# Row maxima of an attention layer: the causal mask added on VectorE instead of TensorE

**Profiler page.** The page is one execution under the profiler, slowest core; times in us unless marked ns, Lnnn a source line. Parts: engine busy times, 40 slices in busy tenths (PEclk is TensorE's granted clock), DMA queues, the critical chain, the costliest instruction groups (busy, mean ns, idle before and its releaser), DMA issues.

```text
span 87.1 us, 1390 instructions; the slowest of 8 cores (85.4 to 87.1 us)
## 1 busy us (share of the span) xinstructions
PE 76.2 (87%) x492; PEld 56.2 (65%) x492; DVE 70.4 (81%) x154; ACT 52.5 (60%) x91; POOL 34.4 (40%) x47
## 2 busy tenths in 40 slices
PE   3993989999699998999999998999999999999300
PEld 1350979999478766673356446854888879999300
DVE  4636892889977999999999966779999979981990
ACT  5014652415999999999759558864894309218130
POOL 7940169510026599999696000000599000000000
PEclk9999999999999999999999999999999999999995
DMA  1989989999999999999400000000000000000003
GB/s 11 249 117 314 351 233 358 327 350 357 324 342 297 373 349 326 341 356 300 194 0 0 0 0 0 0 0 0 8 0 0 0 0 0 8 0 0 0 0 120
DMA packets 2742, 13.08 MB, mean 150 GB/s; under 512 B 304, under 2 KB 816, under 8 KB 1712
## 3 DMA queue, kind: packets, MB, share of 16 engines
q1 hardware_dynamic: 2592, 12.86, 47.0%
q10 hardware_dynamic: 144, 0.13, 0.4%
HBM read 12.73 MB, written 0.26 MB: 149 GB/s over the span
## 4 chain that ended last, share of the span: by engine, by line
PE 61%; DVE 20%; DMA 6%; ACT 5%; issue 3%; SPq 1%; DVEq 0%
PE ps L1041 17%; PE ps L925 7%; PE ps L802 7%; DMA x<-x 6%; PE ps L949 6%; PE ps L1057 5%; DVE mx L641 4%; PE ps L797 4%; PE ps L895 4%; PE ps L971 3%; PE ps L845 2%; PE ps L1000 2%; PE ps L935 2%; DVE kT L614 1%; PE ps L903 1%
## 5 line engine op out<-in xcount | busy, mean ns | idle before, releaser
L374 POOL TENSOR_TENSOR gul<-gu_raw,guh 128x256 fp32r<-128x256 f32 x24 | 19.0, 828 | 10.5 <-ACT guh L420 8.5
L641 DVE TENSOR_REDUCE mx<-ps 128x1 f32<-128x512 f32 (+3 forms) x24 | 13.1, 593 | 1.4 <-PE ps L903 1.3
L486 ACT ACTIVATE probs<-ps 128x384 f32<-128x384 f32 (+1 forms) x24 | 11.6, 533 | 2.1 <-PE ps L925 1.0
L383 POOL TENSOR_TENSOR wdl<-wd_raw,wdh 128x256 fp32r<-128x256 f32 x4 | 5.4, 1369 | 14.7 <-DVE gate_scale L729 14.7
L925 PE MATMUL ps<-qT,kT 128*128 128x256 f32 (+2 forms) x32 | 10.8, 390 | 0.2 <-ACT qT L480 0.2
L895 PE MATMUL ps<-kT,qT 128*128 128x512 f32 (+2 forms) x24 | 9.0, 397 | 0.7 <-ACT qT L434 0.7
L845 PE MATMUL ps<-warm 128*128 128x512 bf16 x23 | 8.0, 500 | 1.3 <-POOL warm L336 1.3
L925 PEld LDWEIGHTS ps<-qT,kT 128*128 128x128 f32 x32 | 5.4, 190 | 3.6 <-ACT probs L486 2.3
L1041 PE MATMUL ps<-gul,x2h 128*128 128x512 f32 (+1 forms) x24 | 6.9, 368 | 0.0
L420 ACT ACTIVATE guh<-gu_raw 128x1024 fp32r<-128x1024 f32 x6 | 6.3, 1058 | 0.0
L391 ACT ACTIVATE sd<-mv,epsc 128x1 f32<-128x1 f32 x8 | 2.2, 293 | 6.7 <-DVE mv L560 6.7
(11 more groups left out here) (124 smaller groups left out, 186.1 us busy)
## 6 DMA issues: line engine op xcount, KB each, us to landing
gu_raw<-gu SPq DMA_DIRECT2D x4, 1024.0 KB, 16.3
wd_raw<-wd SPq DMA_DIRECT2D x1, 2816.0 KB, 16.8
gu_raw<-gu SPq DMA_DIRECT2D x1, 1408.0 KB, 27.2
x<-x SPq DMA_DIRECT2D x4, 256.0 KB, 5.9
wq<-wq SPq DMA_DIRECT2D x1, 1024.0 KB, 9.7
wo_raw<-wo SPq DMA_DIRECT2D x1, 1024.0 KB, 22.9
wk<-wk SPq DMA_DIRECT2D x1, 256.0 KB, 5.9
own<-own SPq DMA_DIRECT2D x1, 256.0 KB, 9.9
```

The costliest lines, as they stand in the source:

```text
L374: ins = pool.tensor_tensor(lo[:, cols], raw[:, cols], hi[:, cols], ALU.subtract)
L486: act.activation(probs[half][:, 2 * pair + e, o:end], ps[:, S_BANK[n % len(S_BANK)], 0:end - o], ACT.Exp, scale=float(SCALE)).then_inc(exp ...
L641: dve.tensor_reduce(mx[j][:, qb, heads[0]:heads[-1] + 1], bank(max_bank(u))[:, 0:(qb + 1) * P * len(heads)].rearrange("p (e n) -> p e n", ...
```

**Old kernel.**

- time, median of 3: 89.07 us
- profiled execution, time: 89.07 us
- its span, slowest core (core 4): 87.1 us
- PE busy: 76.2 us (87%)
- DVE busy: 70.4 us (81%)
- ACT busy: 52.5 us (60%)
- POOL busy: 34.4 us (40%)
- reductions of the maxima, DVE, x24: 13.1 us, 593 ns each
- mask products of the maxima, PE, x24: 5.8 us, 242 ns each

**Reference program.**

```python
qg = q.reshape(bsz, NKV, G, q_len, HD)
scores = jnp.einsum('bkgqd,bkvd->bkgqv', qg, k) * (1.0 / np.sqrt(HD))
causal = jnp.tril(jnp.ones((q_len, q_len), dtype=bool))
scores = jnp.where(causal[None, None, None], scores, jnp.finfo(jnp.float32).min)
probs = jax.nn.softmax(scores.astype(jnp.float32), axis=-1).astype(dt)
out = jnp.einsum('bkgqv,bkvd->bkgqd', probs, v)
```

**Modification.** Units 0 to 3 of each pair (query blocks 3 and 2, one head each) get no mask product: the score product itself ends the group and signals. For these VectorE runs one operation on the unit in PSUM, which adds a mask that is zero but in its last 128 columns, scales by -1, writes the result over the scores, and keeps the running minimum, so that the negated maximum comes out as one column. Units 4 and 5 keep mask product and reduction. The mask becomes the last 128 columns of a 512-column bf16 tile, whose other columns GpSimd sets to zero at the start.

```diff
@@ -54,6 +54,7 @@
 OUT_SCALE = 128.0
 NEG = -1.0e38
 BIG = 3.0e38
+PE_MASKED = (4, 5)
 CAPPED = 2
 PIECE = 256
 CUT = -8192
@@ -190,7 +191,8 @@
         tab, _ = place("tab", [P, T_END], F32)
         warm, _ = place("warm", [P, D], BF16)
         identb, _ = place("identb", [P, P], BF16)
-        maskb, _ = place("maskb", [P, P], BF16)
+        mask_wide, _ = place("mask_wide", [P, S], BF16)
+        maskb = mask_wide[:, S - P:S]
         epsc, _ = place("epsc", [P, 1], F32)
         mx = [place(f"mx{j}", [P, TB, 2], F32)[0] for j in range(NPAIR)]
         ms = [place(f"ms{j}", [P, TB, MROW + MROWS], F32)[0] for j in range(2)]
@@ -343,15 +345,16 @@
             pool.memset(vone[:, :, :, HD:2 * HD], 1.0).then_inc(pads_ready, 1)
             for j in range(2):
                 pool.memset(ms[j][:, :, :], 0.0).then_inc(pads_ready, 1)
+            pool.memset(mask_wide[:, 0:S - P], 0.0).then_inc(masks_ready, 1)
             pool.wait_ge(eye_loaded, 16)
             pool.tensor_copy(identb[:, :], identf).then_inc(masks_ready, 1)
             pool.wait_ge(tab_loaded, 16)
-            pool.tensor_copy(maskb[:, :], tab[:, T_MASK:T_CAP]).then_inc(masks_ready, 1)
+            pool.tensor_copy(maskb, tab[:, T_MASK:T_CAP]).then_inc(masks_ready, 1)
 
             for t in range(TB):
                 pool.wait_ge(xn_ready[t], 1)
             pool.wait_ge(kt_zeroed, 1)
-            pool.wait_ge(masks_ready, 2)
+            pool.wait_ge(masks_ready, 3)
             for n, (rows, value) in enumerate(((slice(MROW, MROW + MROWS), 1.0), (slice(MROW, MROW + 2), 0.0))):
 
                 pool.wait_ge(pads_ready, 6 + n)
@@ -634,12 +637,22 @@
             copy_kT(1)
             low_stacked(1)
 
+            dve.wait_ge(masks_ready, 3)
             for j in range(NPAIR):
                 for u in range(j * PU, (j + 1) * PU):
                     heads, qb = max_unit(u - j * PU)
                     dve.wait_ge(max_psum, u + 1)
-                    dve.tensor_reduce(mx[j][:, qb, heads[0]:heads[-1] + 1], bank(max_bank(u))[:, 0:(qb + 1) * P * len(heads)].rearrange(
-                        "p (e n) -> p e n", e=len(heads)), AX.X, ALU.max, negate=True).then_inc(max_read, 1)
+                    if u - j * PU in PE_MASKED:
+                        dve.tensor_reduce(mx[j][:, qb, heads[0]:heads[-1] + 1], bank(max_bank(u))[:, 0:(qb + 1) * P * len(heads)].rearrange(
+                            "p (e n) -> p e n", e=len(heads)), AX.X, ALU.max, negate=True).then_inc(max_read, 1)
+                        continue
+                    n = (qb + 1) * P
+                    scores = [bank(max_bank(u))[:, i * n:(i + 1) * n] for i in range(len(heads))]
+                    for i, e in enumerate(heads):
+                        ins = dve.tensor_tensor_reduce(
+                            out=scores[i], in0=scores[i], in1=mask_wide[:, S - n:S],
+                            scale=-1.0, scalar=BIG, op0=ALU.add, op1=ALU.min, accum_out=mx[j][:, qb, e:e + 1])
+                    ins.then_inc(max_read, 1)
 
                 dve.wait_ge(max_read, (j + 1) * PU)
                 if j >= 2:
@@ -883,7 +896,7 @@
                 if u == 0:
                     pe.wait_ge(kt_act, 4)
                     pe.wait_ge(kt_dve, 4)
-                    pe.wait_ge(masks_ready, 2)
+                    pe.wait_ge(masks_ready, 3)
                 if u >= len(MAX_BANK):
                     pe.wait_ge(max_read, u - len(MAX_BANK) + 1)
 
@@ -892,16 +905,20 @@
                 j, i = divmod(u, PU)
                 heads, qb = max_unit(i)
                 n = qb + 1
-                pe.matmul(blocks(max_bank(u), n * len(heads)).rearrange("p (e k) q -> p e k q", k=n),
-                          qT[:, j, qb * P:(qb + 1) * P],
-                          kT[:, j, heads[0]:heads[-1] + 1, 0:n * P].rearrange("p e (k q) -> p e k q", q=P),
-                          start=True, stop=False, skip_group_check=True)
+                ins = pe.matmul(blocks(max_bank(u), n * len(heads)).rearrange("p (e k) q -> p e k q", k=n),
+                                qT[:, j, qb * P:(qb + 1) * P],
+                                kT[:, j, heads[0]:heads[-1] + 1, 0:n * P].rearrange("p e (k q) -> p e k q", q=P),
+                                start=True, stop=i not in PE_MASKED, skip_group_check=True)
+                if i not in PE_MASKED:
+                    ins.then_inc(max_psum, 1)
 
             def max_mask(u):
 
+                if u % PU not in PE_MASKED:
+                    return
                 heads, qb = max_unit(u % PU)
                 pe.matmul(blocks(max_bank(u), TB)[:, qb:(qb + 1) * len(heads):qb + 1, :], identb[:, :],
-                          maskb[:, :].unsqueeze(1).broadcast_to([P, len(heads), P]), start=False, stop=True, skip_group_check=True).then_inc(max_psum, 1)
+                          maskb.unsqueeze(1).broadcast_to([P, len(heads), P]), start=False, stop=True, skip_group_check=True).then_inc(max_psum, 1)
 
             def score_waits(j, i):
 
@@ -932,7 +949,7 @@
                 if j == CAPPED:
                     return
                 k, n = S_BANK[(j * SU + i) % len(S_BANK)], len(PARTS[i // 2])
-                pe.matmul(blocks(k, TB)[:, 0:2 * n - 1:2, :], maskb[:, :],
+                pe.matmul(blocks(k, TB)[:, 0:2 * n - 1:2, :], maskb,
                           identb[:, :].unsqueeze(1).broadcast_to([P, n, P]), start=False, stop=True,
                           skip_group_check=True).then_inc(score_psum, 1)
```

**Outcome.** The kernel now needs 1.2% more time.

The changed kernel takes 90.03 us (median of five runs, 89.94 to 91.69), the kernel before takes 88.88 us (five runs, 88.67 to 89.22). The ratio is 1.0117, with a 95% interval of 1.008 to 1.0153: slower, by about 1.1 us or 1.2%, which is clear of the noise but small. In some executions the cores of one die ran slower, whatever the kernel; the ratios leave these out, and where too few undisturbed executions were left for a ratio, their single times are given.

The account below looks back on a forecast made before the run. VectorE was taken to set the pace where the change acts, with TensorE's 1.0 us saving becoming waiting. 89.07 + 1.6 us on VectorE's queue = 90.7, less 0.1 for slack in the last stage: 90.6 us, range 88.9 to 92.6.

Parts of the forecast that it names:

- Each new unit costs VectorE 0.10 to 0.17 us more: VectorE, maxima: main pass stays near 680 ns, writing out the running minimum adds this per unit, 0.4 to 0.7 us per pair.
- The queue grows by 1.6 us over three pairs: VectorE, last three pairs: 12 x 0.135 us lengthen its queue, full until the probabilities are capped near 49.8 us; little is regained.
- Idle time in the first pair hides its share, and TensorE's saving of 1.0 us becomes waiting: First pair's idle VectorE time hides most of its extra; 16 removed mask products, about 0.06 us each, only make TensorE wait.
- The faster side, 88.4 us: VectorE's write-out hides behind the next main pass, TensorE's 1.0 us shows in part; chance of faster 0.15.
- The slower side, 93 us or more: VectorE's SBUF mask read and GpSimd's subtractions block each other: could be 93 us or more; no chance of its own given.

**Why the prediction was right about the time and wrong about the cause.**

The prediction was 90.6 us with a range of 88.9 to 92.6; the kernel took 90.03 us, 1.0117 (1.008 to 1.0153) times the time before. The direction and the size were right. The account behind them was not.

**The main cause.** The change makes VectorE's compiled instruction stream 17 instructions longer, 16 accumulator read-outs and a wait. With them comes one more fetch of an 8 KB block of instructions, and it falls into the last stores of the kernel, at 84.1 to 85.8 us of the span. The end of the span after VectorE's last operation grew from 2.20 to 3.36 us (medians of eight cores), from 2.18 to 3.94 us when the slowest core before is set beside the slowest after. Thirty-four waits that do nothing, added to the kernel before to give it the same stream length of 196 instructions, did the same without the change: an end of 3.73 us and 1.0185 (1.0138 to 1.0232) times the time before. Forty waits added to the changed kernel moved the fetch to 75.5 us, and the end went back to 2.26 us and the time to 0.9932 (0.9898 to 0.9967) of the time before.

The 1.16 us have two parts in the traces (medians of eight cores). The last store packets wait for the fetch: all but one to three of them are done 0.3 to 1.3 us before it ends, and those start right at its end, so that the end of the stores moves from 1.47 to 2.06 us after VectorE's last operation. That they share a DMA engine with the fetch is read from these times. And the signal that the output has landed comes 0.85 us after the last store packet instead of 0.34. From this signal to the end it is 0.39 us before and 0.38 us after, and VectorE's closing drain ends 0.05 us after its last operation in both kernels. So the end waits for the output to land, and not for VectorE's instructions. Why the signal comes later after a fetch was not tried.

The Trainium skill, "Runtime: NRT & Kernel Launch", section "Instruction fetch mechanics", says that the sequencer fetches the next page through a DMA queue of its own, and that crossing a block boundary is mostly hidden. At 75.5 us, and at 77.1 us in the kernel before with 57 such waits, the traces agree, at 85 us they do not: there the end of the kernel became 1.2 us longer, and 1.5 us longer with the 34 waits. The page speaks of blocks of 16 KiB, and the packets here are of 16 KB on TensorE's queue and of 8 KB on this one.

**"Each new unit costs VectorE 0.10 to 0.17 us more": mis-sized.** It is 0.04 us: six units in a row, four of them new, take 3.24 instead of 3.07 us. The read-out of the accumulator was foreseen as an operation of its own, and it lasts 139 ns, but it adds only 0.06 us to the chain. From start to start the second unit of 512 columns takes 0.60 us with the reduction and 0.65 us with the new pass and a read-out.

**"The queue grows by 1.6 us over three pairs": the step that failed.** It grew by nothing. The second and third pair take 4.30 us each and the last 3.81 us, before and after, because each ends with split steps, small operations from SBUF to SBUF, that wait for GpSimd. With GpSimd idle the second split step, on eight columns, lasts 0.17 us, and beside GpSimd's subtractions 0.65 us; in both kernels it ends within 0.03 us after a subtraction does (33.58 after 33.56 us before, 32.72 after 32.69 us after). What the new units took more, the first split step took less (0.36 instead of 0.53 us); it too ends 0.03 us after a subtraction (32.89 after 32.87 us before, 32.03 after 32.00 us after). GpSimd in turn waits for VectorE: the program (`PAUSES`, `max_split`) lets it begin the next six subtractions only when the pair's split is done. Before, the first pair's split ends at 29.28 us, the six subtractions run from 29.36 to 33.56 us, and the next split ends at 33.58 us; after, the same points are 28.42, 28.50, 32.69 and 32.72 us. Six subtractions, 0.70 us each from start to start, fill the 4.30 us in both kernels; in the last pair only five of them run. GpSimd's timeline before and after:

```profile
29.36 12.10 POOL L374 TENSOR_TENSOR gul<-gu_raw,guh 128x256 fp32r<-128x256 f32 x17 [1.76 <-DVE ms L650]
...
28.50 12.09 POOL L377 TENSOR_TENSOR gul<-gu_raw,guh 128x256 fp32r<-128x256 f32 x17 [1.30 <-DVE ms L663]
```

The prediction read a VectorE without gaps as a VectorE full of work, while part of its time was waiting inside an instruction. The Trainium skill, "SBUF — State Buffer", section "SBUF: two separate sides", tells of a port pair that VectorE and GpSimd share under an exclusive lock, held for a whole instruction, and taken by a VectorE operation with two SBUF inputs; the 0.65 us of the second split step, which has two such inputs, agree with that rule. That VectorE's split steps and GpSimd's subtractions set the 4.30 us between them is read from the ends of the instructions and from the program, and was not tried by taking GpSimd's work away.

**"Idle time in the first pair hides its share, and TensorE's saving of 1.0 us becomes waiting": too little.** The first pair got shorter, 4.13 instead of 4.62 us from its first maximum. In it TensorE also makes value and query products, and VectorE waited for it. With the mask products alone left out, and no new operation, it took 4.25 us. So part of TensorE's saving was real: 0.45 us from the queries' end to the first pair's end, with the new operation and without it, and nothing in the later pairs.

**The faster side, 88.4 us,** was given for the case that the write-out hides and TensorE's saving shows in part. That is what the body of the kernel did; with the fetch moved away the kernel took 88.3 to 88.7 us. **The slower side, 93 us or more** through GpSimd and the new operation blocking each other, did not happen: the new 512-column operation lasts 0.70 us at 24.29 us, where GpSimd is idle, and 0.69 us at 32.64 us, where it subtracts.

So the sum, +1.6 us on VectorE, should have been -0.45 us in the first pair, nothing in the others, and +1.2 us or more at the end. That the two came out close is chance.

**What to carry to other kernels.**

When a kernel is timed to a per cent, look at what lies behind the last arithmetic: compare the time from the last operation to the end of the span on all cores, and count the packets of the instruction queues there. If an instruction packet of one kernel falls among the final stores, the comparison also measures the length of an instruction stream; add or remove a few harmless instructions on that engine early in the program and measure again before the idea is dropped. And an engine without gaps may still be waiting inside its instructions: compare the duration of a tiny operation beside a busy neighbour with its duration alone, and look in the program for what the neighbour waits for in turn.

**What the runs showed of the hardware that was not expected.**

- An 8 KB instruction fetch takes 0.3 to 1.6 us, and one to three store packets of each core start only at its end. At 75 to 77 us, with no stores about, it left the end of the kernel at 2.19 and 2.26 us; at 85 us, among the last stores, it made the end 1.2 and 1.5 us longer (medians of eight cores).
- With such a fetch among the stores the signal that the output has landed comes 0.85 us after the last store packet, without it 0.34 us (medians of eight cores).
- With a VectorE stream of 188 instructions the time is 2.19 to 2.50 us longer than the span of the slowest core (the change on two pairs only, and the kernel before with 17 waits; 14 executions), with 179, 196, 208 or 216 instructions 1.85 to 2.14 us. Why is open.
- Two waits on VectorE written one after the other share one compiled instruction: 17, 34 and 57 waits made 9, 17 and 29 instructions.
- The new operation, which reads PSUM and SBUF, writes PSUM and keeps a running minimum, costs 0.61 us on the chain for 512 columns and 0.46 us for 384, with 0.06 us for the read-out. GpSimd's subtractions beside it do not lengthen it (0.70 us at 24.29 us without them, 0.69 us at 32.64 us with them).
